# First stage: normalised rows turned by DMA as f16 halves, routing and expert products as split f16

## The edit

ln2 and ln3 are no longer turned by TensorE. ScalarE writes a normalised half row twice, as f16 high half and as f32 into work_a; VectorE subtracts to get the low half; SyncE issues a DMA transpose per half row and half, eight per tile. The routing product and the expert product become split f16 products, so their factors are scaled and split at the start, and whT gets a low half. Each engine's order within a slot changes: routing comes after the linear attention's transposes, the maximum of crow comes early on VectorE, the weights' maximum is found by ScalarE, the batch's context row loads are spread between transposes. Loads at the start of both stages are reordered.

```diff
-    ln2T = sb("ln2T", [P, DC, P])
+    ln2_half = sb("ln2_half", [P, 2, D], F16)
+    ln3_half = sb("ln3_half", [P, 2, D], F16)
+    ln2T = sb("ln2T", [P, 2, DC, P], F16)
     ln3T = sb("ln3T", [P, 2, DC, P], F16)
-    ra_sb = sb("ra_sb", [P, DC, E + ER])
-    bwt_sb = sb("bwt_sb", [ER, D])
+    ra_sb = sb("ra_sb", [P, 2, DC, E + ER], F16)
+    bwt_sb = sb("bwt_sb", [ER, 2, D], F16)
...
-    T_STAGES = [("expT", 4, 1), ("scores", 1, -2), ("whT", 1, -1), ("probT", 1, -2), ("ln2T", 4, 0), ("ln3T", 4, -1)]
-    W_STAGES = [("down", 1, -1), ("num", 6, 0), ("attn1", 4, 0), ("kvs", 1, 1), ("up", 4, -1), ("pv", 4, -2)]
+    T_STAGES = [("expT", 4, 1), ("scores", 1, -2), ("whT", 1, -1), ("probT", 1, -2)]
+    W_STAGES = [("num", 6, 0), ("attn1", 4, 0), ("down", 1, -1), ("kvs", 1, 1), ("up", 4, -1), ("pv", 4, -2)]
...
+            def turn(slot, stage, g, half, dst, loaded):
+
+                for h, ready in enumerate((ln_high, ln_low)):
+                    sp.wait_ge(ready.sem, ready.after(stage, slot, g + 1))
+                    sp.dma_start_transpose(dst[:, h, g * DC // 2:(g + 1) * DC // 2, :],
+                                           half[:, h, g * D // 2:(g + 1) * D // 2]).then_inc(loaded[g][h], 16)
...
+                    wbank.wait_filled(sp, "num", slot, len(NUM_FILLS) - 1)
+                    sp.dma_start(work_b[:, 0:share], w[bass.ds(slot.n // cuts * P, P),
+                                                       slot.n % cuts * share:(slot.n % cuts + 1) * share]
+                                 ).then_inc(scan_loaded.sem, 16)
...
+                    for g in range(2):
+                        turn(slot, "ln2", g, ln2_half, ln2T, ln2_loaded)
...
+                if here(slot, -1):
+
+                    if here(slot, -2):
+                        tbank.wait_filled(sp, "scores", slot)
+                    for g in range(2):
+                        turn(slot, "ln3", g, ln3_half, ln3T, ln3_loaded)
...
+            def normalise(slot, stage, which, offset, half, loaded, g):
+
+                t = slot.n + offset
+                part = slice(g * D // 2, (g + 1) * D // 2)
+                rows = xt[:, t % TPB, part]
+                if t > 0:
+
+                    act.wait_ge(loaded[g][0], 16 * t)
+                nc.scalar.activation(half[:, 0, part], rows, ACT.Identity, scale=rstd[:, which:which + 1],
+                                     bias=shift[:, which:which + 1])
+                if stage == "ln3" and here(slot, 0):
+
+                    act.wait_ge(ln_low.sem, ln_low.after("ln2", slot, g + 1))
+                nc.scalar.activation(work_a[:].rearrange("p a b -> p (a b)")[:, part], rows, ACT.Identity,
+                                     scale=rstd[:, which:which + 1], bias=shift[:, which:which + 1]
+                                     ).then_inc(ln_high.sem, 1)
...
+                    act.wait_ge(scan_loaded.sem, scan_loaded.after("scan", slot))
+                    nc.scalar.activation(work_b[:, 0:share], work_b[:, 0:share], ACT.Abs,
+                                         accum_out=wmax[:, slot.n:slot.n + 1]).then_inc(scanned.sem, 1)
...
+            def ln_lows(slot, stage, offset, half, loaded, g):
+
+                t = slot.n + offset
+                part = slice(g * D // 2, (g + 1) * D // 2)
+                if t > 0:
+                    dve.wait_ge(loaded[g][1], 16 * t)
+                dve.wait_ge(ln_high.sem, ln_high.after(stage, slot, g + 1))
+                nc.vector.tensor_tensor(half[:, 1, part], work_a[:].rearrange("p a b -> p (a b)")[:, part],
+                                        half[:, 0, part], ALU.subtract).then_inc(ln_low.sem, 1)
...
+                reciprocals(0)
+                for k in range(RING):
+                    if k + 1 < RING:
+                        reciprocals(k + 1)
+                    num(k)
+                exp_low(0)
+                reciprocals(4)
+                exp_low(1)
+                num(4)
+                reciprocals(5)
+                exp_low(2)
+                num(5)
+                exp_low(3)
+                if j == 3 and here(slot, 1):
+                    split_cols(b, p, range(T_EARLY, DC))
+                if j == 2 and here(slot, -2):
+                    split_rows(b - 1, 1 - p, range(N_EARLY))
+                if here(slot, 2):
+                    dve.wait_ge(c_loaded.sem, c_loaded.after("load", slot))
+                    nc.vector.tensor_reduce(ncmax[:], crow[:], AX_X, ALU.max, negate=True).then_inc(cmax_ready.sem, 1)
+                if here(slot, 0):
+                    add(slot, "attn1", 0)
+                    stats(slot, "attn1", 0, LN2)
...
+                    nc.vector.tensor_tensor(whT[:, 1, :], tbank.bank("whT", slot)[:, 0:P], whT[:, 0, :], ALU.subtract
+                                            ).then_inc(tbank.sem("whT", slot), 1)
...
+                    add(slot, "up", -1, row_scale[:])
+                    stats(slot, "up", -1, LN3)
...
+                if here(slot, 0):
+                    for g in range(2):
+                        ln_lows(slot, "ln2", 0, ln2_half, ln2_loaded, g)
...
+                pv(0)
+                pv(1)
+                ln3_lows(0)
+                pv(2)
+                ln3_lows(1)
+                if j == 2 and here(slot, 2) and slot.n > 0:
                     split_cols(b, p, range(T_EARLY))
+                pv(3)
                 if slot.n == tiles - 1:
...
+            def turned(loaded, t):
+
+                def before(c):
+                    if c % (DC // 2) == 0:
+                        for h in range(2):
+                            pe.wait_ge(loaded[c // (DC // 2)][h], 16 * t + 16)
+                return before
...
-                    b = wbank.take(pe, "down", slot)
-                    for c in range(DC):
-                        last = nc.tensor.matmul(b[:, 0:E + ER], ln2T[:, c, :], ra_sb[:, c, :],
-                                                start=(c == 0), stop=(c == DC - 1))
-                    last.then_inc(wbank.filled.sem, 1)
...
+                    b = wbank.take(pe, "down", slot)
+                    split_product(nc, b[:, 0:E + ER], lambda h, c: ln2T[:, h, c, :], lambda h, c: ra_sb[:, h, c, :], DC,
+                                  before=turned(ln2_loaded, slot.n - 1)).then_inc(wbank.filled.sem, 1)
...
-                        nc.tensor.matmul(b[:], whT[:], bwt_sb[:, k * Q:(k + 1) * Q], start=True, stop=True
-                                         ).then_inc(wbank.filled.sem, 1)
+                        split_product(nc, b[:], lambda h, c: whT[:, h, :],
+                                      lambda h, c: bwt_sb[:, h, k * Q:(k + 1) * Q], 1).then_inc(wbank.filled.sem, 1)
...
-                if here(slot, 0):
-                    pe.wait_ge(ln2_ready.sem, ln2_ready.after("ln2", slot))
-                    transposed(tbank, "ln2T", slot, lambda c: work_a[:, c, :])
-                if here(slot, -1):
-                    pe.wait_ge(ln3_ready.sem, ln3_ready.after("ln3", slot))
-                    transposed(tbank, "ln3T", slot, lambda c: work_b[:, c * P:(c + 1) * P])
```

More of the change, by code:

```diff
@@ L384, in stages @@
[L384 to L394, removed]
+                    sp.dma_start(ra_raw, ra.rearrange("p c a -> p (c a)")).then_inc(ra_loaded, 16)
@@ L395, in stages @@
                 if slot.n == 0:
                     load_cols(1, 1)
-                b, j = batch(slot, 0)
+                if slot.n >= TPB and j == 1 and here(slot, TPB):
+                    tbank.wait_filled(sp, "scores", slot)
+                    load_cols(b + 1, (b + 1) % 2)
+                if slot.n == tiles - TPB + 1:
+                    tbank.wait_filled(sp, "scores", slot)
+                    for c in range(0, DC, 4):
+                        sp.dma_start(shared.w0.raw(c, 4), w[c * P:(c + 4) * P, 0:Q].rearrange("(a p) n -> p a n", p=P)
+                                     ).then_inc(w0_loaded[c // 4], 16)
@@ L401, in stages @@
                         wbank.wait_filled(sp, "down", slot)
[L402 to L417, removed]
+                    for g in range(2):
+                        turn(slot, "ln2", g, ln2_half, ln2T, ln2_loaded)
+                rows = j == 1 and here(slot, 0)
+                if slot.n == 1:
+                    sp.wait_ge(raw_low, 2)
+                    sp.wait_ge(ag_scanned, 1)
+                    sp.wait_ge(up_scanned, 2)
+                if here(slot, -1):
+                    if here(slot, -2):
+                        tbank.wait_filled(sp, "scores", slot)
+                    for g in range(2):
+                        turn(slot, "ln3", g, ln3_half, ln3T, ln3_loaded)
+                        if rows:
+                            if slot.n >= TPB:
+                                wbank.wait_filled(sp, "pv", slot, g + 1)
+                            load_rows(b, g)
+                if rows:
+                    for k in range(2, NQ):
+                        if slot.n >= TPB:
+                            wbank.wait_filled(sp, "pv", slot, NQ - 1)
```

(166 more changed lines are left out.)

250 lines of the change are left out of this document (128 added, 122 removed).

## The program it belongs to

```python
x = x + linear_attention(layernorm(x), ctx, ctx)   # softmax over 64-wide heads
h = layernorm(x)                                   # "ln2"
logits = h @ route_w.T                             # 8 experts, top 1
wh = one_hot(argmax) * max(logits) * (h @ A.T)     # 8 experts x rank 16
x = x + wh @ Bw
q = layernorm(x)                                   # "ln3"
x = x + softmax(q @ ctx.T) @ ctx
x = x + dense_and_lora(layernorm(x))               # second stage
```

## Where the time went without the edit

| what | value |
|---|---|
| median of 3 runs | 3032.45 us (3031.37 to 3034.21) |
| profiled execution, its time | 3031.66 us |
| profiled execution, its span | 3029.9 us |
| busy: TensorE, VectorE, ScalarE | 2815.4, 1584.6, 985.1 us |
| turning ln2, window 700 to 1164 us | 160 transposes, 19.1 us, so 1.9 us per tile |
| expert product (bwt_sb, whT), same window | 80 products, 36.0 us, so 3.6 us per tile |
| VectorE's low half of 128x1024 values, second stage | 1225 ns |
| VectorE's scan for the weights' maximum, one per tile | 1.20 us |
| DMA from issue to landing, medians | x load 6.9 us, crow load 4.9 us, store of x 3.9 us, lnT transpose 4.7 us |

### Its profile

The page is one execution under the profiler, slowest core; times in us unless marked ns, Lnnn a source line. Parts: engine busy times, 40 slices in busy tenths (PEclk is TensorE's granted clock), DMA queues, the critical chain, the costliest instruction groups (busy, mean ns, idle before and its releaser), DMA issues. The chain is left out here.

```text
span 3029.9 us, 40923 instructions
## 1 busy us (share of the span) xinstructions
PE 2815.4 (93%) x17088; PEld 1615.5 (53%) x17088; DVE 1584.6 (52%) x3380; ACT 985.1 (33%) x1509; POOL 158.2 (5%) x619
## 2 busy tenths in 40 slices
PE   3889899998989999899838999999999999999999
PEld 2666566666666566566413444444444444444444
DVE  5887878888787878878536222222222222222221
ACT  4555536465464545534315101101101111110110
POOL 0000000000000000000000000000000000000000
PEclk7999999999999999999969999999999999999999
DMA  7224224152432425124172223222322322322321
GB/s 280 76 98 174 84 100 186 70 209 76 156 123 96 167 93 209 50 98 167 56 229 56 70 61 79 76 68 66 84 70 56 84 70 56 84 70 58 82 61 37
DMA packets 191870, 309.51 MB, mean 102 GB/s; under 512 B 137731, under 2 KB 137731, under 8 KB 166659
## 3 DMA queue, kind: packets, MB, share of 16 engines
q1 hardware_dynamic: 191686, 306.89, 30.7%
HBM read 206.20 MB, written 67.11 MB: 90 GB/s over the span
## 5 line engine op out<-in xcount | busy, mean ns | idle before, releaser
L185 PE MATMUL bw_bank<-wt,lnT 128*128 128x512 f16 x4608 | 1012.9, 380 | 3.0 <-DVE wt L172 3.0
L185 PEld LDWEIGHTS bw_bank<-wt,lnT 128*128 128x128 f16 x4608 | 450.9, 98 | 545.3 <-DVE wt L172 5.0
L1231 DVE SCALAR_TENSOR_TENSOR xt<-bw_bank,unscale,xt 128x512 f32<-128x512 f32 x128 | 93.2, 749 | 791.2 <-PE bw_bank L1343 791.2
L185 PE MATMUL w_bank<-ctxN,probT 128*128 128x512 f16 x1536 | 338.7, 380 | 2.7 <-DVE probT L627 1.4
L185 PE MATMUL bw_bank<-w,lnT 128*128 128x512 f16 x1536 | 337.4, 380 | 0.0
L1185 ACT ACTIVATE gate<-gate,small 128x4 f32<-128x4 f32 x32 | 9.5, 297 | 965.8 <-DVE small L1256 965.8
L185 PEld LDWEIGHTS w_bank<-ctxN,probT 128*128 128x128 f16 x1536 | 149.6, 98 | 199.0 <-DVE probT L627 14.6
L185 PEld LDWEIGHTS bw_bank<-w,lnT 128*128 128x128 f16 x1536 | 148.3, 98 | 174.2 <-issue 1.0
L1309 DVE TENSOR_TENSOR ln_half<-ln,ln_half 128x1024 f16<-128x1024 f32 x64 | 78.4, 1225 | 211.9 <-ACT ln_half L1207 211.7
L185 PE MATMUL t_bank<-ctxT,ln3T 128*128 128x512 f16 x768 | 170.7, 379 | 5.1 <-DVE expT L627 3.2
L185 PE MATMUL t_bank<-w,ln3T 128*128 128x512 f16 x768 | 171.0, 379 | 3.8 <-DVE expT L627 3.8
(11 more groups left out here) (158 smaller groups left out, 3246.0 us busy)
## 6 DMA issues: line engine op xcount, KB each, us to landing
xt<-x SPq DMA_DIRECT2D x64, 1024.0 KB, 6.9
crow<-c_rows SPq DMA_DIRECT2D x32, 1024.0 KB, 4.9
ctxN<-c_rows SPq DMA_DIRECT2D x32, 1024.0 KB, 5.4
x<-xt SPq DMA_DIRECT2D x32, 1024.0 KB, 3.9
out<-xt SPq DMA_DIRECT2D x32, 1024.0 KB, 4.8
w<-c_cols SPq DMA_DIRECT2D x16, 1024.0 KB, 9.2
ctxT<-c_cols SPq DMA_DIRECT2D x16, 1024.0 KB, 9.0
ln2T<-w SPq DMA_DIRECT2D x32, 512.0 KB, 6.0
```

Source lines behind the costliest of these rows:

```text
L185: last = nc.tensor.matmul(dst, left(hl, c), right(hr, c), start=(c == 0 and n == 0), stop=(stop and c == blocks - 1 and n == 2))
L1231: nc.vector.scalar_tensor_tensor(part, wbank.bank("main", slot, k)[:], unscale[:, 0:1], part, ALU.mult, ALU.add).then_inc(wbank.sem("main" ...
```

## Forecast, written ahead of the run

VectorE was to set the first stage's pace: 38 us work plus 3 us stalls, 41 instead of about 44.2 us per tile; 32 tiles times 3.2 us save 100 us, second stage unchanged, giving 2930 us, range 2875 to 2995.

## Timing with the edit

Slower: a run takes 8.4% more time than it did.

The changed kernel takes 3288.55 us (median of 4 runs, 3277.94 to 3295.02) beside 3032.91 us of the kernel before on the same chip: ratio 1.084, 95% interval 1.081 to 1.087. Its profiled execution has a span of 3293.0 us. It is 256 us slower, where 100 us less were forecast.

What follows compares the result with a forecast made beforehand.

Steps and rivals of the forecast that it cites:

- 38 us of VectorE work plus 3 us of stalls is 41: First stage, per tile: VectorE's work goes from 36 to 38 us, 3 us of estimated stalls are added, instead of about 44.2.
- TensorE set the pace before: First stage before the change: TensorE, busy 374.07 of 400 us, sets the pace; VectorE, busy 325.38, comes next.
- The way to slower: SyncE's store and x load before crow's maximum: 8 us of stalls per tile, 46 us a tile, 3090 us; slower 0.09.
- the whole allowance for stalls: First stage, per tile: 3 us, an estimate, for eight transposes loading the DMA queue and delaying crow.
- TensorE's saving: First stage, per tile: turning ln2 and ln3, routing and expert product save 6.4 us of work, plus 1.8 of waits.
- the routing product: TensorE, per tile: from 32 f32 products, 4.0 us, to 48 f16 ones at 59 ns, 2.9 us.
- VectorE's work per tile: First stage: from 36 to 38 us; low halves replacing ln3T add 2.3, the scan leaving takes 1.2, other work adds about 0.7.

## Looking back

### Why the prediction was wrong

**The main cause.** For every tile a block of 128 context rows, crow, is loaded, and VectorE takes its maximum. The new order puts that maximum early in VectorE's part of a tile, some 6 us of its own work behind the last addition of the tile before. But crow is loaded only after that addition: the result is stored, the x load waits for the store to land, and the crow load is issued after it and takes 7 us. From the end of the addition to the maximum pass 14.6 us, and VectorE's way from the maximum to the next last addition takes 33.5, so in this order one maximum follows the other after 48.1 us in a plain tile, which took 41.8 before. With the maximum alone moved back, behind some 10 us of VectorE's other work and with every DMA as it was, the kernel took 3138.83 us instead of 3288.55 (150 us of the 256), and the wait for crow fell from 162.8 to 10.0 us. With only SyncE's order changed, crow ahead of the x load, it took 3169.37 us.

**The step that failed** is the sum "38 us of VectorE work plus 3 us of stalls is 41". The work was right: VectorE is busy for 987.60 of 1400 us, and four tiles take 216.1 us (753.93 to 970.01), 54.0 each, so 38.1 us are work. The stalls were not: 15.9 us. Of them 5.5 are crow's, by the first of these rows of VectorE's waits in the changed kernel, 100 to 1500 us (time in all, times, longest), 143.2 of 1400 us:

```profile
DVE ncmax L882 <- DMA crow<-c_rows: 143.2, 20, 9.3
DVE ln_half L728 <- ACT work_a L610: 87.2, 52, 6.1
DVE nsmax L920 <- PE t_bank L185: 61.1, 25, 2.6
```

Of the rest, 5.2 us per tile are waits for ScalarE and 4.5 for TensorE, in the same list of waits. Even without crow 3 us was no reading of the profile. Before the change VectorE was busy for 1121.44 of 1400 us, so it already stood idle for 8.9 of 44.8 us per tile (four tiles from 754.35 to 933.70). Its longest waits then, 100 to 1500 us, were mostly for TensorE:

```profile
DVE nsmax L782 <- PE t_bank L185: 69.4, 16, 8.8
DVE rden L764 <- PE w_bank L921: 68.3, 15, 5.2
DVE ln3T L625 <- ACT ln3T L514: 46.2, 44, 4.6
DVE hs L725 <- PE w_bank L903: 39.8, 24, 2.3
```

The forecast said that TensorE set the pace before, and allowed VectorE 3 us of waits in all once TensorE's work fell, so it left no room for most of these waits. In part that was right: waits for TensorE go from 5.9 us per tile to 4.5, and to 3.2 with the later maximum. But waits for ScalarE, which the forecast did not name, go from 2.1 to 5.2 and 6.4, above all because ScalarE must write the low half's source before VectorE can subtract (87 us above). With the later maximum VectorE still idles for 10.6 of 48.6 us (four tiles from 737.83 to 932.17).

**The way to slower was named and underrated.** The forecast said that store and x load stand between the end of a tile and crow's maximum, gave this 8 us of stalls and 3090 us, and put the chance of slower at 0.09. The durations were in the profile before: the store took 3.9 us to land and crow 4.9, and the 24 us from crow's issue to its use hid both. Laid against the 6 us of work that the new order leaves between the last addition and the maximum, their 8.8 us make a wait of about 3 us for crow alone, an estimate that already takes up the whole allowance for stalls. The chain then measured 14.6 us and not 8.8: the store was issued 1.3 us after the addition, behind the transposes, the x load 6.0 us after the store, and crow took 7.0 us. The Trainium skill, page "DMA: Bandwidth & Descriptors", section "Rules for kernel authors", says to issue a DMA early, to compute, and to wait on its semaphore late. The runs agree: the same load with its use some 10 us later is 150 us cheaper in a whole run.

**TensorE's saving** was sized at 6.4 us per tile and is 2.2: 1318.69 of 1400 us at 44.8 us a tile are 42.2, 1038.51 at 54.0 are 40.1. Half of the gap is the routing product: 2.9 us were forecast, 48 products take 5.1 us, more than the 4.0 in f32. Most of the rest are two groups of f32 products that the change left as they were and that are busy for longer, kv with work_b (126.8 us over the run before, 160.2 after, 1.0 per tile) and the turning of crow (64.4 and 84.5, 0.6 per tile). Three stretches of one tile of the changed kernel show what happened to routing (routing, scores, the 128-wide products; the clock is the third number from the end):

```profile
964.80:968.80 4.00, 3.91 (x35) 3.92 (x36) 4.00 (x8) 1.56 (x2) 0.00 (x0) 0.50 0.00 0
969.80:975.00 5.20, 5.20 (x28) 2.41 (x26) 2.64 (x9) 0.00 (x0) 0.94 (x3) 1.00 0.02 5
975.00:978.00 3.00, 3.00 (x52) 2.99 (x51) 2.70 (x9) 2.11 (x4) 0.10 (x1) 1.00 0.58 175
```

TensorE idled 7.0 us before the routing products, waiting for VectorE behind crow, and they ran at a granted clock of 0.50, 1.2 GHz; what followed ran at 1.00, 2.4 GHz. So the stall also took the saving in routing. It is a follow-on: with the maximum moved back the same products take 82 ns each over the run, 106 with the maximum early, and the kernel gains about what crow's wait gives.

**What is left,** 106 us with crow out of the way, lies in the tiles in which VectorE also splits context blocks. VectorE's copies of hs, the routing results, one per tile, bound four tiles of the kernel before and four of the one with the later maximum:

```profile
754.35 0.30 DVE L725 COPY hs<-w_bank 128x136 f32<-128x136 f32 x1 [1.63 <-PE w_bank L903]
796.15 0.30 DVE L725 COPY hs<-w_bank 128x136 f32<-128x136 f32 x1 [1.63 <-PE w_bank L903]
837.96 0.30 DVE L725 COPY hs<-w_bank 128x136 f32<-128x136 f32 x1 [1.64 <-PE w_bank L903]
892.88 0.29 DVE L725 COPY hs<-w_bank 128x136 f32<-128x136 f32 x1
933.70 0.30 DVE L725 COPY hs<-w_bank 128x136 f32<-128x136 f32 x1 [1.64 <-PE w_bank L903]
```
```profile
737.83 0.30 DVE L887 TENSOR_SCALAR hs<-w_bank 128x136 f32<-128x136 f32 x1 [0.64 <-PE w_bank L185]
798.12 0.30 DVE L887 TENSOR_SCALAR hs<-w_bank 128x136 f32<-128x136 f32 x1
841.09 0.24 DVE L887 TENSOR_SCALAR hs<-w_bank 128x136 f32<-128x136 f32 x1
882.32 0.24 DVE L887 TENSOR_SCALAR hs<-w_bank 128x136 f32<-128x136 f32 x1
932.17 0.30 DVE L887 TENSOR_SCALAR hs<-w_bank 128x136 f32<-128x136 f32 x1 [0.84 <-PE w_bank L185]
```

VectorE's work per tile rose from 35.9 to 37.9 us (1093.41 of 1400 at 48.6), as forecast. In the two plain tiles that costs next to nothing: they take 43.0 and 41.2 us, 41.8 before. The two with splits take 60.3 and 49.9 us where they took 54.9 and 40.8; that is 14.4 of the 15.0 us which the four tiles lose, and the other batches of four look alike. VectorE works 3.6 us longer in these two and idles 10.8 us longer. TensorE idles in them too: it waits 86.4 us over the run, before routing, for an addition that VectorE does behind the splits. Whether another place for the splits would give the time back was not tried, so the cause of what is left stays open. Two moves took something off it: turning only the high halves, four transposes instead of eight, gave 28 us; doing VectorE's subtraction of ln2 later, away from GpSimd's small steps, gave 14.5 us.

### What to carry to other kernels

When an order of work is changed, take every load whose use moves and write the loop down: from the last use of the old buffer through store, wait, issue and landing to the first use of the new data, plus the engine's own way back; if that sum is above the tile's work, expect it to be the tile's time. Idle time of the second-busiest engine is not the first one's load until a trace of its waits says so; a forecast that turns its busy time into the new period needs the waits added, those it has now and those that the new order brings. A cut of work on the engine that sets the pace is worth nothing when the new order makes that engine wait for longer than the cut.

### What the runs showed of the hardware

Two small GpSimd instructions on 128x1 values, a product and a sum, took 0.19 us each in the kernel before, but 1.04 and 1.18 us when VectorE subtracted two SBUF tensors at the same time. GpSimd and VectorE in one plain tile of the changed kernel:

```profile
985.89 1.04 POOL L513 TENSOR_TENSOR shift<-mv,consts 128x1 f32<-128x1 f32 x1 [6.76 <-DVE mv L719]
986.89 1.18 POOL L514 TENSOR_TENSOR veps<-mv,consts 128x1 f32<-128x1 f32 x1
```
```profile
985.73 2.29 DVE L728 TENSOR_TENSOR ln_half<-work_a,ln_half 128x1024 f16<-128x1024 f32 x2
```

Each step ends about when one of the two 1.2 us subtractions ends, and with the subtractions moved away both steps are back at 0.2 us in the mean. The Trainium skill, page "SBUF — State Buffer", section "Who interferes with whom", says that a VectorE instruction with two SBUF inputs contends with a GpSimd instruction that reads SBUF, over a pair of ports that they share under an exclusive lock. The trace agrees, with 1.04 and 1.18 us beside 0.19.

The other surprise is the size of the clock's part. After 7.0 us without work TensorE ran the 48 routing products at a granted clock of 0.50, 1.2 GHz, in 5.1 us; in a plain tile with the later maximum, without that wait and at 1.00, the same 48 took 3.0 us.
